# Streamed slot marks for both router choices, and a later weight load, in a two-layer MoE kernel

### What is the reference?

```python
x = x + 0.5 * moe(_layernorm(x), Wg, W_in, W_out)
x = x + attention(_layernorm(x), keys, values)      # gelu scores, divided by their norm
x = x + 0.5 * moe(_layernorm(x), Wg, W_in, W_out)

# moe: E = 8 experts, K = 2 choices, capacity C = 1280 slots of an expert
probs = softmax(xf @ Wg)
top_vals, top_idx = top_k(probs, K)
flat_idx = top_idx.T.reshape(-1)                    # all first choices, then all second ones
onehot = one_hot(flat_idx, E)
cum = cumsum(onehot, axis=0) - 1
loc = take_along_axis(cum, flat_idx[:, None], axis=1)[:, 0]   # the slot inside the expert
keep = loc < C
gates = top_vals * keep, divided by their sum
hid = gelu(inp @ W_in[:, :F]) * (inp @ W_in[:, F:])  # F = 512
out_e = hid @ W_out
y = (out_e[e_flat, l_flat] * gates).sum(choices)
```

### Which lines change?

`MARKS` falls from 3 buffers to 2, each now for both choices. Each chunk marks both choices in one set of wide operations whose operands are all 16-bit (`place_lo` and `place_hi` were 32-bit), laid out with the four tiles innermost. A second choice's slot is counted from the expert's end here (its marks use a reversed iota), so that it does not need the totals; `route_second` with its 8 steps is gone, and `route_rows` merges the two tables. The tile code moves from GpSimd to VectorE. The marks share their memory with `rows` and `io`. In the expert stage the weight load waits for the second gather of sums of the new expert, and the first pieces of the split move: they are done at (chunk 2, step 0), (3, 0), (3, 2) and (4, 0).

```diff
+PIECE_AT = {(2, 0): 0, (3, 0): 1, (3, 2): 2, (4, 0): 3}
...
-MARKS = 3
+MARKS = 2
...
             def experts(layer):
...
                 with sp.Fori(0, NPAIR - 1) as i:
                     for b in range(2):
 
-                        sp.wait_ge(w_split, i * (2 * PIECES) + PIECES * (layer * E + b + 2))
+                        q = (b + 1) * CPE + 1
+                        sp.wait_ge(sum_loaded[q % 2], i * (32 * PAIR // 2) + 32 * (layer * LAYER_CHUNKS // 2 + q // 2 + 1))
                         load_weights(i * 2 + (b + 2))
...
             def front(i, s, last=False):
...
-                    if ft == 0 and q % CPE and not (last and b == 1):
+                    if (q % CPE, ft) in PIECE_AT and not (last and b >= 1):
 
                         act_e.wait_ge(w_loaded, i * 64 + 32 * (layer * E + b + 2))
-                        weights_hi(1 - b, q % CPE - 1)
+                        weights_hi(1 - b, PIECE_AT[q % CPE, ft])
...
-            for r in range(CH):
-                code_tiles(marks_count(0, 1) + r, 1, r)
...
-            second_marks(0, bank[5])
...
-            def mark(g, k, r):
+            def mark(g, r):
...
-                nc.vector.tensor_tensor(oh_hi[:, g % MARKS, :, :], per_slot(iota_hi[:], ST_ALL), per_tile(place_hi[:, tiles], ST_ALL), ALU.is_equal)
-                ins = nc.vector.tensor_tensor(oh_lo[:, g % MARKS, :, :], per_slot(iota_lo[:], P), per_tile(place_lo[:, tiles], P), ALU.is_equal)
-                ins.then_inc(marks_ready, 1)
+                    return a.unsqueeze(2).broadcast_to([P, K, n, CT])
+
+                ins = nc.vector.tensor_tensor(oh_hi[m], iota_hi[:], per_tile(place_hi[:], ST_ALL), ALU.is_equal)
+                ins.then_inc(oh_hi_ready, 1)
+                nc.vector.tensor_tensor(oh_lo[m], iota_lo[:], per_tile(place_lo[:], P), ALU.is_equal)
+                dve.wait_ge(oh_hi_ready, g + 1)
+                codes = tile_code[:, CT * (r % CH):CT * (r % CH + 1)].unsqueeze(1).broadcast_to([P, K * ST_ALL, CT])
+                nc.vector.tensor_tensor(oh_code[m][:, 0, :, :, :].rearrange("p k n t -> p (k n) t"),
+                                        oh_hi[m].rearrange("p k n t -> p (k n) t"), codes, ALU.mult).then_inc(marks_ready, 1)
...
-            def route_second(layer, totals_src, last_src, src):
+            def route_rows(layer, totals_src, last_src):
...
-                slot_places(1, slice(0, T))
-                for r in range(CH):
-                    mark(marks_count(layer, 1) + r, 1, r)
...
                 route_place(c, bank[5])
-            route_second(0, RT, bank[4], bank[5])
-            for n in range(2 * KT):
-                dve.wait_ge(keyT_hi, n + 1)
...
+                if c >= 4:
+                    n = c - 4
+                    dve.wait_ge(keyT_hi, n + 1)
...
+            route_rows(0, RT, bank[4])
```

More of the change, by code:

```diff
@@ L51 @@
 XN = 4
-MARKS = 3
+MARKS = 2
+MARK_COLS = K * CT * (P + 3 * ST_ALL)
 EPS = 1e-5
@@ L93, in macaron_kernel @@
         sqsum = sb("sqsum", [P, 2, CW])
[L95 to L99, removed]
-        pcol = sb("pcol", [P, 1])
[L101 to L104, removed]
+        slots = sb("slots", [P, IN_BUFS * SL * DR + 2 * SL * D])
+        pcol = sb("pcol", [P, 1])
+        tile_code = sb("tile_code", [P, T], BF16)
+        iota_lo = sb("iota_lo", [P, K, P, CT], BF16)
+        iota_hi = sb("iota_hi", [P, K, ST_ALL, CT], BF16)
+        table = sb("table", [P, K, 2, ST_ALL])
+        parts = sb("parts", [P, 2, ST_ALL])
         rows_in = sb("rows_in", [P, ST_ALL], I32)
@@ L137, in macaron_kernel @@
         loc = sb("loc", [P, K, T])
-        place_lo = sb("place_lo", [P, T])
-        place_hi = sb("place_hi", [P, T])
-        full = sb("full", [P, T])
+        place_lo = sb("place_lo", [P, K, CT], BF16)
+        place_hi = sb("place_hi", [P, K, CT], BF16)
+        rank_hi = sb("rank_hi", [P, K, CT])
+        full = sb("full", [P, K, CT])
         half_gate = sb("half_gate", [P, T, K])
@@ L144, in macaron_kernel @@
         bank = [ctx.enter_context(nc.psum_tensor(f"bank{i}", [P, 512], F32)) for i in range(8)]
+        rows = slots[:, 0:IN_BUFS * SL * DR].rearrange("p (a d) -> p a d", d=DR)
+        io = slots[:, IN_BUFS * SL * DR:].rearrange("p (a d) -> p a d", d=D)
+        marks_b = slots[:].bitcast(BF16)[:, 0:MARKS * MARK_COLS].rearrange("p (m n) -> p m n", m=MARKS)
+        oh_lo = [marks_b[:, m, 0:K * CT * P].rearrange("p (k n t) -> p k n t", k=K, t=CT) for m in range(MARKS)]
+        oh_hi = [marks_b[:, m, K * CT * P:K * CT * (P + ST_ALL)].rearrange("p (k n t) -> p k n t", k=K, t=CT) for m in range(MARKS)]
+        oh_code = [marks_b[:, m, K * CT * (P + ST_ALL):MARK_COLS].rearrange("p (a k n t) -> p a k n t", a=2, k=K, t=CT)
+                   for m in range(MARKS)]
         key_raw = w_raw[:, 0:ST * D].rearrange("p (s d) -> p s d", s=ST)
@@ L157, in macaron_kernel @@
         sum_rows = [io[:, SL * b:SL * (b + 1), :] for b in range(2)]
-        val_raw = rows[:].rearrange("p a d -> p (a d)")[:, 0:ST * D].rearrange("p (s d) -> p s d", s=ST)
+        val_raw = (act[:, 2:ACTS, :].rearrange("p a (s d) -> p (a s) d", d=D), sqsum[:].rearrange("p a (s d) -> p (a s) d", d=D))
         w_flat = w_hl[:].rearrange("p b h n -> p (b h n)")
@@ L179, in macaron_kernel @@
         marks_ready, marks_done, table_added = sem("marks_ready"), sem("marks_done"), sem("table_added")
-        tile_coded, partition_coded = sem("tile_coded"), sem("partition_coded")
+        oh_hi_ready, partition_coded, iota_ready = sem("oh_hi_ready"), sem("partition_coded"), sem("iota_ready")
         totals_done, rows_ready, exp_in, exp_done = sem("totals_done"), sem("rows_ready"), sem("exp_in"), sem("exp_done")
@@ L215, in xn_slot @@
             return r % XN if r < CH else 2 + r % 2
-        def marks_count(layer, k):
-            return (K * layer + k) * CH
         block = ctx.enter_context(nc.Block())
@@ L230, in _ @@
             sp.dma_start(key_raw, key_v).then_inc(key_loaded, 16)
-            sp.dma_start(val_raw, val_v).then_inc(val_loaded, 16)
+            for h in range(2):
+                sp.dma_start(val_raw[h], val_v[:, h * (ST // 2):(h + 1) * (ST // 2), :]).then_inc(val_loaded, 16)
             def store_xn(r):
@@ L300, in _ @@
             nc.gpsimd.memset(xn[:, :, :, D:DR], 0.0).then_inc(zeros_ready, 1)
-            nc.gpsimd.memset(io[:], 0.0)
+            nc.gpsimd.memset(io, 0.0)
             nc.gpsimd.memset(neg_half[:], -0.5)
@@ L305, in _ @@
             nc.gpsimd.iota(iota_e[:], pattern=[[1, E]], base=0, channel_multiplier=0, allow_small_or_imprecise_dtypes=True)
-            nc.gpsimd.iota(tile_code[:], pattern=[[1, K * T]], base=1, channel_multiplier=0, allow_small_or_imprecise_dtypes=True)
+            nc.gpsimd.iota(tile_code[:], pattern=[[1, T]], base=1, channel_multiplier=0, allow_small_or_imprecise_dtypes=True)
             nc.gpsimd.iota(pcol[:], pattern=[[0, 1]], base=0, channel_multiplier=1, allow_small_or_imprecise_dtypes=True)
-            nc.gpsimd.iota(iota_lo[:], pattern=[[1, P]], base=0, channel_multiplier=0, allow_small_or_imprecise_dtypes=True)
-            nc.gpsimd.iota(iota_hi[:], pattern=[[P, ST_ALL]], base=0, channel_multiplier=0, allow_small_or_imprecise_dtypes=True)
             nc.gpsimd.memset(before[:], 1.0)
@@ L466, in experts @@
                 pair(NPAIR - 1, True)
-            for c in range(3):
-                power_b(c)
+            power_b(0)
+            nc.gpsimd.iota(iota_hi[:, 0, :, :], pattern=[[1, ST_ALL], [0, CT]], base=0, channel_multiplier=0,
+                           allow_small_or_imprecise_dtypes=True)
+            nc.gpsimd.iota(iota_hi[:, 1, :, :].rearrange("p (e n) t -> p e n t", e=E), pattern=[[ST_E, E], [-1, ST_E], [0, CT]],
+                           base=ST_E - 1, channel_multiplier=0, allow_small_or_imprecise_dtypes=True)
+            power_b(1)
+            nc.gpsimd.iota(iota_lo[:, 0, :, :], pattern=[[1, P], [0, CT]], base=0, channel_multiplier=0,
+                           allow_small_or_imprecise_dtypes=True)
+            nc.gpsimd.iota(iota_lo[:, 1, :, :], pattern=[[-1, P], [0, CT]], base=P - 1, channel_multiplier=0,
+                           allow_small_or_imprecise_dtypes=True).then_inc(iota_ready, 1)
+            power_b(2)
             part = TOKENS // 4
@@ L478, in _ @@
                     power_b(c + 3)
-                code_tiles(c, 0, c)
                 if c < 4:
                     if c == 0:
-                        pool.wait_ge(val_loaded, 16)
+                        pool.wait_ge(val_loaded, 32)
                     st = slice(c * (ST // 4), (c + 1) * (ST // 4))
-                    link(nc.gpsimd.tensor_copy(val[:, HI, st, :], val_raw[:, st, :]))
-                    nc.gpsimd.tensor_tensor(val[:, LO, st, :], val_raw[:, st, :], val[:, HI, st, :].bitcast(F32), ALU.subtract).then_inc(val_ready, 1)
+                    raw = val_raw[c // 2][:, c % 2 * (ST // 4):(c % 2 + 1) * (ST // 4), :]
+                    link(nc.gpsimd.tensor_copy(val[:, HI, st, :], raw))
```

(119 more changed lines are left out.)

14 lines of the change are left out of this document (1 added, 13 removed).

### What did one profiled run look like?

How to read it: one execution, slowest core, us unless ns; L and a number is a source line. 1 busy time by engine, 2 the same in 40 slices (tenths; PEclk the granted TensorE clock), 3 DMA queues, 4 the chain that set the end, 5 groups by cost and what they waited for, 6 DMA issues and landing times.

```text
span 1155.3 us, 22620 instructions
## 1 busy us (share of the span) xinstructions
PE 1029.2 (89%) x7922; PEld 993.8 (86%) x7922; DVE 795.7 (69%) x2384; ACT 417.0 (36%) x842; POOL 694.5 (60%) x728
## 2 busy tenths in 40 slices
PE   4754999899999999969999999349999999999996
PEld 3653999899999999858999998339999999899996
DVE  4987767677777777635566665567677776777764
ACT  3532323222222222147777776232222222222221
POOL 3435667667676677525445444367676776676764
PEclk9955999999999999979999999559999999999999
DMA  9522333342333422160111111133343324422320
GB/s 326 179 62 83 62 127 87 120 127 73 117 114 94 127 79 79 56 201 20 37 38 37 38 37 56 37 93 62 121 125 93 95 82 132 134 75 87 90 62 9
DMA packets 68591, 106.10 MB, mean 92 GB/s; under 512 B 20884, under 2 KB 51608, under 8 KB 68448
## 3 DMA queue, kind: packets, MB, share of 16 engines
q0 software_dynamic: 23680, 56.62, 16.8%
q1 hardware_dynamic: 44832, 48.44, 13.4%
HBM read 81.98 MB, written 37.95 MB: 104 GB/s over the span
## 4 chain that ended last, share of the span: by engine, by line
PE 71%; issue 9%; DVE 8%; POOL 6%; DMA 3%; ACT 2%; POOLq 0%; SPq 0%; DVEq 0%
PE bank L593 35%; PE bank L606 18%; PE bank L683 7%; PE bank L694 5%; PE bank L575 3%; POOL oh_code L348 2%; POOL w_hl L356 1%; PE bank L538 1%; DVE stats L904 1%; POOL token_sums L403 1%; DMA token_sums<-io,cur_out 1%; PE bank L530 1%; DMA io<-token_sums,cur_out 1%; DVE io L1091 1%; ACT xn L756 1%
## 5 line engine op out<-in xcount | busy, mean ns | idle before, releaser
L593 PE MATMUL bank<-xT,w_hl 128*128 128x256 f32 x3840 | 525.3, 287 | 4.8 <-DVE xT L1043 2.8
L593 PEld LDWEIGHTS bank<-xT,w_hl 128*128 128x128 f32 x3840 | 488.8, 194 | 5.8 <-DVE xT L1043 3.6
L801 ACT ACTIVATE act<-bank 128x256 f32<-128x256 f32 x320 | 122.9, 384 | 546.6 <-PE bank L593 544.8
L606 PE MATMUL bank<-w_hl,m_ring 128*128 128x256 f32 x1920 | 284.4, 284 | 13.4 <-DVE m_ring L1076 13.3
L606 PEld LDWEIGHTS bank<-w_hl,m_ring 128*128 128x128 f32 x1920 | 253.6, 192 | 16.3 <-DVE m_ring L1076 14.2
L1072 DVE TENSOR_TENSOR act<-act,bank 128x256 f32<-128x256 f32 x320 | 133.6, 417 | 135.0 <-ACT act L801 134.8
L378 POOL DMA_INDIRECT rows<-normed_tokens,cur_in x160 | 161.9, 1012 | 71.4 <-issue 33.6
L1076 DVE TENSOR_TENSOR m_ring<-act,m_ring 128x256 fp32r<-128x256 f32 x320 | 137.0, 428 | 10.9
L505 POOL TENSOR_TENSOR sqsum<-sqsum,sq 128x512 f32<-128x512 f32 x56 | 72.6, 1297 | 92.0 <-ACT sq L871 91.8
L394 POOL DMA_INDIRECT io<-token_sums,cur_out x80 | 84.8, 1060 | 47.9 <-DMA token_sums<-io,cur_out 24.9
L394 POOL DMA_INDIRECT io<-out_x,cur_out x80 | 84.8, 1060 | 46.8 <-DMA out_x<-io,cur_out 23.8
(11 more groups left out here) (132 smaller groups left out, 1030.6 us busy)
## 6 DMA issues: line engine op xcount, KB each, us to landing
w_raw<-in_L_ffn_W_in SPq DMA_DIRECT2D x16, 1024.0 KB, 5.4
normed_tokens<-xn SPq DMA_DIRECT2D x16, 516.0 KB, 4.2
w_raw<-in_L_ffn_W_out SPq DMA_DIRECT2D x16, 512.0 KB, 7.0
x<-in_L_attn_inputs SPq DMA_DIRECT2D x8, 512.0 KB, 7.6
out_x<-x SPq DMA_DIRECT2D x8, 512.0 KB, 2.9
x<-token_sums SPq DMA_DIRECT2D x7, 512.0 KB, 7.3
rows<-normed_tokens,cur_in POOLq DMA_INDIRECT x160, 3.6
io<-token_sums,cur_out POOLq DMA_INDIRECT x80
```

The costliest lines, as they stand in the source:

```text
L593: mm = nc.tensor.matmul(bank[s % 4][:, half * SW:(half + 1) * SW], w_in_hl[:, (q // CPE) % 2, a, kt, f0:f0 + P], xT[:, q % 2, c, kt, 0:SW] ...
L606: mm = nc.tensor.matmul(bank[4 + q % 2][:, sl * D:(sl + 1) * D], m_ring[:, s % 4, a, sl * P:(sl + 1) * P], w_out_hl[:, q // CPE, c, ft, :] ...
L801: nc.scalar.activation(m_act[:, s % 4, :], bank[s % 4][:, 0:SW], ACT.Gelu).then_inc(gelu_done, 1)
```

### What were the times without the change?

| what | before |
|---|---|
| median time of three runs | 1160.0 us |
| the profiled execution's own time | 1157.04 us |
| its span | 1155.3 us |
| first routing, 0 to 109 us: TensorE, VectorE busy | 56.6, 83.5 us |
| first experts, 109 to 494 us: TensorE, VectorE busy | 368.9, 272.1 us |
| attention, 494 to 730 us: TensorE, VectorE busy | 220.9, 138.8 us |
| end of second routing, 730 to 772 us: TensorE, VectorE busy | 14.3, 29.7 us |
| second experts, 772 to 1155.3 us: TensorE, VectorE busy | 368.4, 271.6 us |

### What was expected?

Each routing's end was taken as bound by a serial VectorE chain, the expert stages by TensorE. Routing -21, waits +50 and old idle time -10 gave +19 us, near 1178; it predicted 1176 us, range 1140 to 1196.

### Did it help?

The kernel now needs 4.3% more time.

The kernel after took 1208.94 us, the median of four runs (1205.85 to 1211.0), against 1159.87 us before (also four runs now): a ratio of 1.0434, 95% interval [1.0393, 1.0474]. It is 49 us slower. The profiled execution of after spans 1208.9 us, that of before 1155.3 us, so the two traces differ by 53.6 us.

The account below looks back on a forecast made before the run.

Parts of the forecast that it names:

- The landing: Expert stages: the load lands near 282.5 us, where ScalarE's first piece in chunk 2 has its place at 274.71.
- The wait on TensorE: Expert stages: TensorE waits for hidden values 4 to 4.5 us at each of 12 loads, +50 us.
- The old idle time that goes: Expert stages: about 10 us of the idle time at changes of expert in the kernel before disappears.
- The clock: Expert stages: the sum counted TensorE's waits only, with no term for slower products behind them.
- The routing: Both routings' ends: eight second marking steps leave, saving 13 us in the second layer and 8 net in the first, -21 us.

Follow-up runs that it names:

- the routing alone: The kernel after with the weight load's old trigger and the pieces' old places put back, new routing kept: 1141.01 us against 1155.68 us before, ratio 0.9875.

### Why was the prediction right in direction and wrong in size?

The forecast was 1176 us in a range of 1140 to 1196; the time is 1208.94 us. (The forecast's sum of +19 us on 1160 gives 1179; the difference to 1176 is small.) Slower was right, and so was the late load as the reason. What failed is the sum: it had no term for the slower clock behind the waits, 18.2 us, had the waits themselves 9.4 us too small and the routing's gain 6.5 us too large.

**The main cause.** The load of the next expert's weights was put behind the new expert's second gather of sums, and lands after ScalarE needs its first piece. In the trace of after ScalarE waits for W_out 101.1 us at 12 loads, 8.4 us each, and TensorE stands behind it 59.4 us (12 waits between 0.9 and 10.1 us) before its second product; the products right behind most of these waits run at the lower clock, 18.2 us more of busy time. With the late load alone put into the kernel before, the time went from 1155.7 to 1223.5 us; with the old trigger put back in the kernel after it took 1141.2 us; and with the late load kept but the pieces of the split moved one chunk later it took 1147.7 us. So the loss is the wait for late data, with the slow clock that follows it, and not the traffic of the load, nor the places of the pieces, nor the new routing.

Step by step:

- **The landing, nearly right.** The forecast had the load land 7.8 us after the first piece's place (282.5 against 274.71). The trace has 8.4 us in the mean. It allowed TensorE some 3.3 us of slack behind that; at one change of expert ScalarE waits 9.44 us and TensorE 5.96 us, which is 3.5 us less, and in the mean it is 3.5 us too.
- **The wait on TensorE, too small.** The forecast was 4 to 4.5 us at each of 12 loads, 50 us in all. It was 4.9 us in the mean, 59.4 us, since the load landed 0.6 us later in the mean than forecast, and the 50 us stood at the low end of the forecast's own 4 to 4.5 us. The landings also spread, with ScalarE's waits between 4.4 and 13.5 us where the estimate was one landing.
- **The old idle time that goes, right.** The forecast gave 10 us back. Of the 61.2 us of idle time before the second product in the after trace, 59.4 us are the new waits, so the 13.4 us of before are nearly gone; with the pieces one chunk later, 3.4 us were left of it.
- **The clock, missed: this is the step that failed most.** The sum held only waits, and put what follows a wait at nothing. But the products themselves take 18.2 us more (525.3 to 534.5 us and 284.4 to 293.4 us), all in the expert stages. In nine of the 12 cases the six products right behind the wait take 1.65 us; of the three others (0.98 us), the one with a wait of 3.62 us has its next twelve at 2.68 us, against 1.60 us at full clock. Right behind one wait of 5.96 us the granted clock is 0.50, and that of the expert stages as a whole falls from 0.99 and 0.98 to 0.96 and 0.95, which is time at the lower of the two levels, 1.2 instead of 2.4 GHz. Without the long waits (the late load kept, the pieces one chunk later) the products' time is 524.8 and 283.1 us, as before. The Trainium skill, "TensorE: Matmul & The Clock Gate", section "HAM oscillation — how this bites in real kernels", describes such a case, TensorE waiting for a DMA and starting the next work at the lower clock; this trace agrees behind ten of the 12 waits (2.31 to 2.76 us for twelve products) and not behind those of 0.90 and 1.60 us.
- **The routing, too good.** The forecast was -21 us: 8 net in the first routing, 13 in the second. It was 10.1 us in the first and 9.3 us in the second, less 4.9 us in the attention: 14.5 us by the traces and 14.7 us with the routing alone on the chip. The serial end of the second routing, from the totals to the table of rows, fell from 18.0 to 3.0 us, more than the 13 us forecast, but its whole stretch fell only by 9.3 us. Two terms were not in the sum. The marks' matmuls in the attention, where TensorE is the limit, doubled in number and took 7.95 us instead of 2.65 us in the records. And GpSimd, freed of the tile codes, starts its weight splits earlier, beside three VectorE operations on the chain, which take 1.7 to 1.9 us instead of 0.2 to 0.3 us; with the splits held until after that chunk's marks these operations were back at 0.2 to 0.3 us, that step of the chain was 5.2 us shorter, and the time between the two expert stages fell by 3.9 us. (The kernel took 1134.0 us instead of 1141.0 us; the rest of these 7.0 us is not explained.)

The terms as measured: -10.1 - 9.3 + 4.9 for the routing, +49.7 of idle time of TensorE and +18.2 of slow clock in the expert stages, +0.2 between the stages, 53.6 us, the difference of the two traces. The forecast's sum had +19. Of the 34.6 us between them, 18.2 are the clock, 6.5 the routing (-21 against -14.5), and about 10 the net idle time (+49.7 against +40). The measured terms account for the whole difference.

### What carries over to other kernels?

When a load is made to wait for something later, put beside each other the time of the new trigger, the landing, and the place where an in-order engine first needs the data; then move the need by as much as the landing, and check that the end of the work that moved still fits too. Here even that did not pay: with the late load and the pieces one chunk later the kernel took 1147.7 us, and with the load as early as before 1141.2 us. Where the waits come on the engine that sets the time, add to their sum what they cost in clock: here 18 us on 59 us. An engine that is relieved of small work starts its next large one sooner; look at what that then runs beside.

### What did the runs show of the hardware?

- A wait of TensorE costs more than its length. Waits of 5.1 us and more were each followed by products at about half the rate (six in 1.65 us, then twelve in 2.31 to 2.76 us, instead of 0.88 and 1.60 us); so was one of 3.44 us. After one of 3.62 us the first six took 0.98 us and the next twelve 2.68 us. After waits of 0.9 and 1.6 us the next twelve took 1.60 us. The length of the wait alone does not decide it: in the kernel before, waits of 1.92 and 2.51 us were followed by twelve products in 2.79 and 2.75 us, and others of 1.75 and 1.93 us were not.
- VectorE's small operations, down to 16 columns, take 1.7 to 1.9 us while GpSimd runs a 768-column two-tensor operation of 1.8 us, about as long as that operation itself. Waiting for its end would look like this, but no run took it apart. The Trainium skill, "GPSIMD Engine Reference", section "Specifications", states that GpSimd shares its SBUF interfaces with VectorE and that they contend when VectorE's instruction has two SBUF inputs or is in a two-port mode; the comparison and the scan among the three slow operations have two SBUF inputs, and with the splits held until after the marks they fell back to 0.2 to 0.3 us, which agrees. The third is a copy with one input, which was slow too; no run shows its mode.
- A two-tensor comparison with all operands 16-bit did 1024 columns in 0.68 us, as long as 512 columns with one 32-bit operand; the layout changed together with the type.
- The marks' matmuls with 16-bit operands read at a stride of four elements took 0.166 us each in the attention (7.95 us over 48), where contiguous ones took 0.110 us (2.65 us over 24). Stride and number changed together, so that the stride is the reason was only argued.
